# Attention and mixture-of-experts kernel: another order of the opening, with two heads' q and k stacks made by selector products

## The diff under test

Of the opening, k's first half is projected first, while x is normalized, and then q's. For heads 0 and 1 the stacks of 96 partitions are made by TensorE: 0/1 selectors (built by GpSimd out of the identity) multiply the three parts, and ScalarE copies the results to the places where the loads put them. Heads 2 and 3 of that group still come through DRAM, as do all later groups. The second half of k and all of v move to steps 2 to 14, among the units. The loads come in another order, with the adjacency in three pieces and every mask row in a buffer of its own; VectorE prepares two of the four mask rows. VectorE takes the Newton step of the inverse deviation from GpSimd, and the idle products ahead of the first score are left out.

```diff
-WARM = {"start": 24, "scores": 20, "norm": 12, "softmax": 0}
-
-
+WARM = {"start": 15, "norm": 12, "softmax": 0}
+
+
+BY_TENSOR = 2
+
+
+START = [(-15, "k", 0, "dve", 3), (-13, "xT", 0, "act", 4), (-13, "xT", 1, "act", 5), (-11, "q", 0, "dve", 6),
+         (-10, "sk", 0, "act", 3), (-9, "sk", 1, "act", 4), (-8, "q", 1, "dve", 0), (-7, "sq", 0, "act", 5),
+         (-6, "sq", 1, "act", 6)]
+START_LATER = [(2, "k", 1, "dve"), (5, "v", 0, "dve"), (8, "v", 1, "dve"), (11, "v", 2, "dve"), (14, "v", 3, "dve")]
...
+            def load_first_adj(i):
+                lo, hi = ((0, 1), (1, 2), (2, QT))[i]
+                sp.dma_start(am[0][:, lo:hi, :], adj.rearrange("(n p) k -> p n k", p=P)[:, lo:hi, :]).then_inc(s_adj0[i], 16)
...
             load_x(0)
+            sp.dma_start(wk[:, :, :], WkT.rearrange("(c p) f -> p c f", p=P)).then_inc(s_wk, 16)
             load_ctx(0)
-            for t, src in ((wq, WqT), (wk, WkT)):
-                sp.dma_start(t[:, :, :], src.rearrange("(c p) f -> p c f", p=P)).then_inc(s_w, 16)
             for i, src in enumerate((bq, bk)):
-                sp.dma_start(bqk[:, i, :], src.rearrange("(c p) -> p c", p=P), allow_slow_non_contiguous=True).then_inc(s_w, 16)
+                sp.dma_start(bqk[:, i, :], src.rearrange("(c p) -> p c", p=P), allow_slow_non_contiguous=True).then_inc(s_bqk, 16)
+            sp.dma_start(wq[:, :, :], WqT.rearrange("(c p) f -> p c f", p=P)).then_inc(s_w, 16)
+            for qt in range(2):
+                load_first_adj(qt)
+                load_mask(0, qt)
+            load_first_adj(2)
+            for qt in range(2, QT):
+                load_mask(0, qt)
             sp.dma_start(wv[:, :, :], WvT.rearrange("(c p) f -> p c f", p=P)).then_inc(s_wv, 16)
             sp.dma_start(bv_b[:, :], bv.rearrange("(a f) -> a f", a=1).to_broadcast([P, D])).then_inc(s_wv, 16)
-            load_adj(0)
-            for qt in range(2):
-                load_mask(0, qt)
             load_x(1)
...
                 if s == -1:
+                    store_parts(0, 1)
                     store_parts(0, 0)
-                    load_mask(0, 3)
-                    store_parts(0, 1)
                     for G in range(2):
                         load_qk(G)
...
+                lo_h = 0 if G else BY_TENSOR
+                sp.dma_start(qs[G % QK_RING][:, lo_h:4, :], q_d[b, 4 * g + lo_h:4 * g + 4].rearrange("h k d t -> (k d) h t")).then_inc(s_qkin[G % QK_RING], 16)
                 for lo, hi in PAIR_RUNS:
-                    src = k_d[b, 4 * g:4 * g + 4, 0:hi - lo].rearrange("h k d t -> (k d) h t")
-                    sp.dma_start(ks[G % QK_RING][DH * lo:DH * hi, :, :], src).then_inc(s_qkin[G % QK_RING], 16)
+                    src = k_d[b, 4 * g + lo_h:4 * g + 4, 0:hi - lo].rearrange("h k d t -> (k d) h t")
+                    sp.dma_start(ks[G % QK_RING][DH * lo:DH * hi, lo_h:4, :], src).then_inc(s_qkin[G % QK_RING], 16)
...
-                    if r == 1:
+                    if r == (16 if b == 1 else 1):
                         load_ctx(b)
...
+            for t in (sp[SP_RING - 4], sp[SP_RING - 3]):
+                i = pool.memset(t[:, :], 0.0)
+            link(i)
+            pool.wait_ge(s_ident, 1)
+            picked = ident[:, 0:BY_TENSOR * DH].rearrange("p (h d) -> p h d", d=DH)
+            for kind, (lo, hi) in enumerate(PAIR_RUNS):
+                pool.tensor_copy(selectors[0][:, kind, :, lo:hi, :], picked.unsqueeze(2).to_broadcast([P, BY_TENSOR, hi - lo, DH]))
+            for c, kind in enumerate(K_PART):
+                last = pool.tensor_copy(selectors[1][:, kind, :, c, :], picked)
+            last.then_inc(s_sel, 1)
...
-                link(pool.tensor_tensor(rs[:, 0, :], rs[:, 1, :], half[:, :], ALU.pow))
-                link(pool.tensor_tensor(rs[:, 2, :], rs[:, 0, :], rs[:, 0, :], ALU.mult))
-                link(pool.tensor_tensor(rs[:, 2, :], rs[:, 2, :], rs[:, 1, :], ALU.mult))
-                link(pool.tensor_scalar(rs[:, 2, :], rs[:, 2, :], -0.5, 1.5, ALU.mult, ALU.add))
-                pool.tensor_tensor(rs[:, 0, :], rs[:, 0, :], rs[:, 2, :], ALU.mult).then_inc(s_rstd, 1)
...
-                    for qt in range(QT):
+                    for qt in range(2):
                         build_am(0, qt)
...
+                if j.kind in ("sk", "sq"):
+                    i = act.activation((qs, ks)[j.kind == "sk"][0][:, j.i, :], m[0:6 * DH, :], ACT.Copy)
...
+            def first_am(qt):
+
+                m, signal, count = mask_place(0, qt)
+                dve.wait_ge(signal, count)
+                dve.wait_ge(s_adj0[2], 16)
+                link(dve.tensor_scalar(m[:, :], m[:, :].bitcast(I32), 0.0, MASKED, ALU.is_equal, ALU.mult))
+                dve.tensor_tensor(am[0][:, qt, :], m[:, :], am[0][:, qt, :], ALU.subtract).then_inc(s_am0, 1)
+
             def apply(n, b, t):
                 if t == 0:
                     dve.wait_ge(s_rstd, n + 1)
+                    link(dve.tensor_tensor(rs[:, 2, :], rs[:, 0, :], rs[:, 0, :], ALU.mult))
+                    link(dve.scalar_tensor_tensor(rs[:, 2, :], rs[:, 2, :], -0.5, rs[:, 1, :], ALU.mult, ALU.mult))
+                    link(dve.scalar_tensor_tensor(rs[:, 0, :], rs[:, 2, :], 1.5, rs[:, 0, :], ALU.add, ALU.mult))
...
-                    q, p = q32[n], parts[n]
-                    link(dve.tensor_copy(p[:, 0, :], q[:, :]))
+                    q, p, made = q32[n], parts[n], 3 * (n == 0)
+                    dve.tensor_copy(p[:, 0, :], q[:, :]).then_inc(s_parts0, 1)
+                    dve.wait_ge(s_parts0, made + 1)
                     link(dve.tensor_tensor(q[:, :], q[:, :], p[:, 0, :], ALU.subtract))
-                    link(dve.tensor_copy(p[:, 1, :], q[:, :]))
+                    dve.tensor_copy(p[:, 1, :], q[:, :]).then_inc(s_parts0, 1)
+                    dve.wait_ge(s_parts0, made + 2)
...
-                if s == -14:
-                    dve.wait_ge(s_w, 16 * 4)
-                    dve.wait_ge(s_wv, 16 * 2)
+                if s in (-11, -6):
+                    first_am(2 if s == -11 else 3)
+                if s == 0:
                     dve.wait_ge(s_setup, 3)
...
+                if G == 0 and h < BY_TENSOR and qt == 0:
+                    wait_job(pe, "sk", 0, h)
+                    wait_job(pe, "sq", 0, h)
+                if u == 4 * BY_TENSOR or (G and u % 16 == 0):
                     pe.wait_ge(s_qkin[G % QK_RING], 16 * 4 * (G // QK_RING + 1))
...
+                if kt == 0 and G % 4 == 0:
+                    wait_job(pe, "v", G // 4, 3)
...
-                    wait_job(pe, "xT", b, 1)
-                    pe.wait_ge(s_cin, 16 * (b + 1))
+                    if j.kind == "q":
+                        wait_job(pe, "xT", b, 1)
+                    else:
+                        pe.wait_ge(s_cin, 16 * (b + 1))
                     if b == 0 and i == 0:
-                        pe.wait_ge(s_w, 16 * 4)
+                        pe.wait_ge(s_w if j.kind == "q" else s_wk, 16)
...
+                if j.kind in ("sk", "sq"):
+                    n = int(j.kind == "sk")
+                    if j.kind == "sk" and i == 0:
+                        pe.wait_ge(s_sel, 1)
+                    for kind in range(3):
+                        if i == 0:
+                            pe.wait_ge(s_parts0, 3 * (n == 0) + kind + 1)
+                        last = pe.matmul(m[0:6 * DH, :], selectors[n][:, kind, i, :, :].rearrange("p c d -> p (c d)"), parts[n][:, kind, :],
+                                         start=(kind == 0), stop=(kind == 2))
...
-                if s == 0:
-                    keep_warm(WARM["scores"])
-                    pe.wait_ge(s_setup, 3)
-                    wait_job(pe, "v", 0, 3)
```

More of the change, by code:

```diff
@@ L57, with __init__ @@
 class Job:
-    def __init__(self, step, kind, b, i, engine, edge):
+    def __init__(self, step, kind, b, i, engine, edge, bank=None):
         self.first = step - (kind in "qk" and not edge)
         self.step, self.kind, self.b, self.i, self.engine = step, kind, b, i, engine
-        self.edge = edge
+        self.edge, self.bank = edge, bank
 def plan_jobs(B):
@@ L73, in plan_jobs @@
         at = BATCH_STEPS * (b - 1)
[L74 to L80, removed]
+        if b == 0:
+            jobs += [Job(step, kind, 0, i, engine, True, bank) for step, kind, i, engine, bank in START]
+            jobs += [Job(step, kind, 0, i, engine, False) for step, kind, i, engine in START_LATER]
+        else:
+            steps = (FIRST_PROJECTIONS if b == 1 else PROJECTIONS[:4]) + PROJECTIONS[4:]
+            kinds = [("xT", 0, "act"), ("xT", 1, "act"), ("q", 0, "dve"), ("k", 0, "dve"), ("q", 1, "dve"),
+                     ("k", 1, "dve"), ("v", 0, "dve"), ("v", 1, "dve"), ("v", 2, "dve"), ("v", 3, "dve")]
+            for step, (kind, i, engine) in zip(steps, kinds):
+                jobs.append(Job(at + step, kind, b, i, engine, False))
         last = b == B - 1
@@ L100, in plan_jobs @@
         j.done = done[j.engine]
```

(75 more changed lines are left out.)

## What the kernel has to compute

```python
def attention(query, key, value, adj, mask, Wq, bq, Wk, bk, Wv, bv, Wo, bo):   # H = 16 heads of D = 16
    Q, K, V = heads(query, Wq, bq), heads(key, Wk, bk), heads(value, Wv, bv)
    scores = jnp.einsum('bhqd,bhkd->bhqk', Q, K) / jnp.sqrt(jnp.float32(D))
    scores = scores + adj[None, None, :, :]
    scores = jnp.where(mask == 0, -jnp.inf, scores)
    weights = jax.nn.softmax(scores, axis=-1)
    out = jnp.einsum('bhqk,bhkd->bhqd', weights, V)
    return out.transpose(0, 2, 1, 3).reshape(b, s, E) @ Wo.T + bo

x = x + attention(layernorm(x), ctx, ctx, adj, mask, ...)   # x, ctx: 4 x 512 x 256
x = x + ffn(layernorm(x), ...)   # shared expert, and 16 experts that each take their 256 best tokens
```

## The kernel as it stood

| what | before |
|---|---|
| time, median of 3 | 794.88 us (794.34 to 795.16) |
| profiled execution | 795.88 us, its span 794.1 us |
| busy PE / DVE / ACT / POOL | 726.4 / 606.3 / 495.1 / 271.1 us |
| the chain that ended last | PE 72%, DVE 12%, issue 6% |
| opening: x lands, first q bias, first score product | 4.46, 17.25, 37.78 us |

### Its profile

One profiled execution on the slowest core, in us unless ns is written; L12 is line 12 of the kernel. 1 busy time (PEld: TensorE's weight loads), 2 busy tenths in 40 slices (PEclk: granted clock), 3 DMA queues, 4 the chain that ended last, 5 costly groups with the idle time before them and its releaser, 6 DMA issues.

```text
span 794.1 us, 15193 instructions
## 1 busy us (share of the span) xinstructions
PE 726.4 (91%) x5368; PEld 583.5 (73%) x5368; DVE 606.3 (76%) x1411; ACT 495.1 (62%) x834; POOL 271.1 (34%) x274
## 2 busy tenths in 40 slices
PE   7689999999999999998679787899999999999993
PEld 5455565657565656565568677899999999999993
DVE  2587897788788787873577962988888888888760
ACT  1087888877886889884224211666676676667651
POOL 5626713453163700102233323133333333333313
PEclk8979999999999999999799998999999999999997
DMA  6574526522441411002500003776767777777512
GB/s 218 150 245 104 151 62 160 142 67 61 147 131 44 120 41 40 28 1 80 186 0 28 27 28 120 238 208 191 212 195 207 214 208 204 199 213 203 159 40 26
DMA packets 78718, 101.22 MB, mean 127 GB/s; under 512 B 5696, under 2 KB 55616, under 8 KB 78656
## 3 DMA queue, kind: packets, MB, share of 16 engines
q1 hardware_dynamic: 72512, 92.05, 38.7%
q0 software_dynamic: 6144, 8.39, 6.1%
HBM read 82.59 MB, written 17.83 MB: 126 GB/s over the span
## 4 chain that ended last, share of the span: by engine, by line
PE 72%; DVE 12%; issue 6%; POOL 3%; DMA 2%; ACT 2%; SPq 1%; DVEq 0%; ACTq 0%; POOLq 0%
PE ps_t L1175 9%; PE ps_u L1184 7%; PE ps_t L1240 7%; PE ps_t L1241 6%; PE ps_t L1242 6%; PE ps_s L1165 5%; PE ps_s L1358 4%; PE ps_s L1360 4%; PE ps_s L1359 4%; DVE sp L879 2%; PE ps_m L1204 2%; DVE pt L887 2%; PE ps_u L1240 2%; PE ps_u L1241 2%; PE ps_u L1242 2%
## 5 line engine op out<-in xcount | busy, mean ns | idle before, releaser
L716 ACT ACTIVATE sp<-sp,mn 128x512 f32<-128x512 f32 x256 | 180.2, 720 | 73.4 <-DVE mn L879 72.1
L879 DVE CUSTOM_DVE_ANT_0 sp<-ps_s,am 128x512 f32<-128x512 f32 x256 | 171.7, 686 | 59.9 <-PE ps_s L1165 59.2
L1175 PEld LDWEIGHTS ps_t<-ident,sp 128*128 128x128 f32 x1024 | 125.8, 142 | 52.9 <-issue 25.5
L1175 PE MATMUL ps_t<-ident,sp 128*128 128x128 f32 x1024 | 157.6, 277 | 7.4 <-DVE pt L887 3.2
L1240 PE MATMUL ps_t<-x_hi,w_hi 128*128 128x256 f32 x384 | 110.6, 288 | 2.9 <-DVE x_lo L1103 2.9
L1241 PE MATMUL ps_t<-x_lo,w_hi 128*128 128x256 f32 x384 | 107.9, 281 | 0.0
L1242 PE MATMUL ps_t<-x_hi,w_lo 128*128 128x256 f32 x384 | 107.7, 281 | 0.0
L1165 PE MATMUL ps_s<-ks,qs 96*128 96x512 bf16 x256 | 99.6, 390 | 3.7 <-DMA ks<-k_parts 3.3
L723 ACT ACTIVATE pt<-ps_t 128x512 f32<-128x512 f32 x160 | 93.6, 585 | 9.3 <-PE ps_u L1184 8.8
L687 POOL DMA_INDIRECT xg<-xn_rows,idx x32 | 37.8, 1182 | 174.1 <-DVE wt L1098 169.1
L846 ACT ACTIVATE gl<-ps_t 128x256 f32<-128x256 f32 x96 | 36.8, 383 | 70.2 <-PE ps_t L1242 69.4
(11 more groups left out here) (214 smaller groups left out, 1559.6 us busy)
## 6 DMA issues: line engine op xcount, KB each, us to landing
raw<-in_WgT SPq DMA_DIRECT2D x32, 512.0 KB, 4.0
raw<-in_WuT SPq DMA_DIRECT2D x32, 512.0 KB, 3.7
wd<-in_WdT SPq DMA_DIRECT2D x32, 512.0 KB, 4.4
q_stacks<-parts SPq DMA_DIRECT2D x48, 128.0 KB
qs<-q_stacks SPq DMA_DIRECT2D x16, 384.0 KB, 4.6
am<-in_adj SPq DMA_DIRECT2D x4, 1024.0 KB, 7.3
mk<-in_mask SPq DMA_DIRECT2D x16, 256.0 KB, 6.3
k_parts<-parts SPq DMA_DIRECT2D x24, 128.0 KB
```

Of the source, the lines that this page charges most:

```text
L716: act.activation(sp[u % SP_RING][:, :], sp[u % SP_RING][:, :], ACT.Exp, bias=mn[:, u % SP_RING:u % SP_RING + 1], scale=-1.0).then_inc(s_ex ...
L879: dve.tensor_tensor_reduce(sp[u % SP_RING][:, :], ps_s[u % 3][:, :], am[b % 2][:, qt, :], 1.0, LARGEST, ALU.add, ALU.min, mn[:, u % SP_RIN ...
L1175: i = pe.transpose(ps_t[s % 3][:, P * qt:P * qt + P], sp[(4 * h + qt) % SP_RING][:, P * kt:P * kt + P], ident[:, :])
```

## Forecast, written ahead of the run

Latency was taken to bind, not an engine: scores wait for q and k parts to go through DRAM and back. Unit 8 9.4 us earlier, less 2.8 for v, nets 6.6, giving 788.3 us, range 784.5 to 792.3.

## Measured

The edit saved 1.1% of the run time.

The changed kernel takes 786.82 us (median of 4, 783.29 to 789.2) against 795.02 us of the kernel before on the same chip (median of 4, 794.34 to 796.59): 0.9889 of the time, interval 0.986 to 0.9918. The profiled execution took 786.11 us, its span is 784.3 us. One execution of the kernel before, beside the experiments, took 1029.93 us at a granted clock of 0.647 and is left out of every comparison.

A forecast was written before the change was run, and what follows sets the result against it.

The forecast's parts named there:

- First score at about 22 us: Opening, heads 0 and 1: with stacks from selector products and ScalarE copies, the first score comes some 15 us earlier.
- q's parts at about 20: Opening: with k ahead, q's parts were expected at about 20 us, against 21.74 before.
- the feared case: Opening: mask rows and lowered TensorE clock delay q's parts to 26 us, unit 8 to 40.3; time 796.4 us.
- Unit 8 at 34.3 us: First unit of head 2, through DRAM: 20 + 3.8 + 4.6 + 5.9 us, about 9.4 earlier than 43.75.
- 8.4 had been summed: Trip of q's parts, heads 2 and 3: six stores issue in 3.8 us, then land 4.6 later.
- 2.8 us given back by the v products: Steps 5 to 14: three of four v products, 3.72 us of TensorE in all, stand behind the stall, costing about 2.8.
- The rest should shift: All work behind the opening: expected earlier by the net 9.4 - 2.8 = 6.6 us.

## Afterwards

### Why the prediction was nearly right in its sum, and which steps of it were off

The forecast was 788.3 us and a gain of 6.6; measured are 786.82 us and a gain of 8.2 (0.9889 of the time).

The main cause is the one forecast: the opening waits for q's parts to go to DRAM and back, and the change both shortens that trip and fills it. The starts of the score units show it in two shares. The rest of the new order alone (k first, so that k's stores no longer stand behind q's and q's parts come earlier), with the selector products left out and v and k's second half put back ahead of the first score, brings unit 40 forward by 5.8 us and the last unit by 3.8. Selectors and later v together add 4.7 at either place (10.5 and 8.5 with both). In these unit starts they pay only as a pair: at unit 40, with v behind the first scores but no selectors the advance was 2.0 us, and the kernel took 796.0 us against 794.8 before; with selectors but v ahead it was 6.2 and 788.2 us. The selectors make eight units to run in the wait, and the later v keeps their way free; without the later v the selectors add 0.4 us to the order's 5.8, and without the selectors the later v takes 3.8 from it. Part of the 3.8 may be the clock's, as TensorE then idles 16.45 us and starts the units at a granted clock of 0.50.

Where the trip got shorter can be read off the traces. The first load is issued 5.9 us earlier (26.05 against 31.96). Of these, 2.0 lie ahead of q's first store: q's projection took 1.98 us at a granted clock of 1.00, instead of 3.75 at 0.50, where TensorE had idled 2.43 us ahead of it; now it makes k's first half there. The other 3.9 lie between first store and first load, 6.3 us instead of 10.2: six issues stand there instead of ten, and the last landing takes 3.25 us instead of 4.55. No run separates k's place from the other changes of the order.

Point by point:

- **First score at about 22 us, q's parts at about 20.** Near: 20.94 and 19.72. Of the feared case, a lowered TensorE clock at q's projection and VectorE's mask rows ahead of q's parts, the first didn't come: the clock is 1.00 in the first 20 us. The second cost 0.7 us: with the first of these mask rows moved behind q's parts, q's stores began that much earlier.
- **Unit 8 at 34.3 us, as the trip takes what it took before.** The step that failed, by 3.5 us: unit 8 came at 30.84. Of these, 0.3 are q's parts. The stores' way to the first load's issue took 26.05 - 19.72 = 6.33 us where 8.4 had been summed: one issue was counted twice, since the landing is counted from the start of the last one, and that landing took 3.25 us, not 4.55. From the load's issue to the score product of unit 8 it took 4.4 us instead of 5.9, for half as many heads (with four heads, in the two kernels without selectors, 5.8). VectorE's pass, at which units are counted, starts 0.4 us behind the product, which the sum left out.
- **2.8 us given back by the v products behind the wait.** The size was near, 2.4 us between units 8 and 40, but that is luck in part: 0.5 of them are TensorE's wait for the next batch's context at unit 26, and part of the rest ran at a lowered clock. With the first of VectorE's mask rows moved behind q's parts the clock stayed at 1.00 there, and the same three v products gave back only 1.1 us between units 8 and 16, where the kernel after gave back 1.9.
- **"The rest should shift" by the net of these.** Wrong: the prediction passed over the Newton step, which the diff puts on VectorE for every normalization. Its three small operations put 0.59 us into VectorE's row; at three of the six normalizations among the units behind the opening the advance fell by just that, and in all from 10.5 us at unit 40 to 8.5 at the end. With the step back on GpSimd the advance stayed at 9.25 to 9.27 from unit 16 to the last.

The two misses have opposite signs (3.5 us too little won, 2.0 too little lost); that the sum came near is luck to that extent.

A cost that the new chain shows: one of the casts of q's parts takes 1.25 us on it, and the same cast of k's parts 0.43. It starts at 16.54 us, while GpSimd adds a mask row from 16.23 to 17.49. The Trainium skill says on the page "SBUF — State Buffer", section "SBUF: two separate sides", that GpSimd and VectorE, the latter in a mode that uses both its ports or with two SBUF inputs, share one pair of ports under an exclusive lock held for a whole instruction. The trace agrees here, in that this cast ends at 17.78, 0.3 us behind GpSimd's row; with VectorE's first mask row moved behind q's parts it again ended 0.3 us behind that row (17.08 against 16.80). It doesn't agree for k's cast, which ran from 11.09 to 11.52 us inside another GpSimd operation, the compare of a mask row from 10.19 to 12.19, and took its 0.43 us all the same; there the measurement decides.

### What to carry to other kernels

Where a tile waits for a trip through DRAM, count the trip from the last issue that is in its way, and look for work that needs only what is already on the chip; but clear the way of that work too, as selectors and later v were worth 4.7 us of advance together, and 0.4 and -3.8 us singly. Compare two traces by the start of the same unit all the way through: an advance that falls in equal steps names its cause by the size of the step. Small operations moved to a full engine for the sake of one early use can be paid at every later use, here 2.0 us in all; move them for that one use alone.

### What the runs showed of the hardware that was not expected

**TensorE's clock was lowered behind the wait for the loads in two of three profiles.** The windows around unit 8 (start and end, length in us, busy us and instructions of PE, PEld, DVE, ACT and POOL, granted clock, DMA share, GB/s) of the kernel after, of the one with the later Newton steps put back on GpSimd, and of the one with VectorE's first mask row moved behind q's parts:

```profile
30.40:32.00 1.60, 1.58 (x8) 1.40 (x9) 1.04 (x3) 0.42 (x1) 1.46 (x3) 0.79 1.17 207
32.00:34.00 2.00, 2.00 (x8) 1.36 (x8) 0.80 (x3) 0.36 (x2) 1.53 (x2) 0.50 0.75 190
34.00:36.00 2.00, 2.00 (x13) 1.69 (x12) 2.00 (x10) 1.34 (x3) 0.00 (x0) 0.81 0.55 193
```

```profile
30.40:32.00 1.60, 1.20 (x5) 1.01 (x6) 0.56 (x1) 0.00 (x0) 1.54 (x2) 0.50 1.18 161
32.00:34.00 2.00, 2.00 (x7) 1.43 (x6) 0.48 (x3) 0.72 (x1) 1.31 (x2) 0.50 0.68 188
34.00:36.00 2.00, 2.00 (x9) 1.54 (x8) 1.57 (x5) 0.83 (x2) 0.00 (x0) 0.50 0.55 192
```

```profile
30.40:32.00 1.60, 1.60 (x12) 1.27 (x11) 1.12 (x6) 0.72 (x1) 1.46 (x3) 1.00 1.08 185
32.00:34.00 2.00, 1.83 (x12) 1.24 (x10) 2.00 (x9) 1.33 (x3) 0.96 (x1) 1.00 0.58 194
34.00:36.00 2.00, 2.00 (x13) 1.17 (x12) 1.69 (x9) 2.00 (x4) 1.27 (x2) 1.00 0.55 192
```

TensorE had idled 3.27, 3.88 and 2.38 us ahead of unit 8. The clock is 0.50 (1.2 GHz) from 32 to 34 us in the first, 0.50 throughout in the second and 1.00 throughout in the third, and from unit 8 to unit 16 it took 12.3, 13.4 and 11.4 us. So in these three a load that let unit 8 start 1.1 or 1.7 us later was paid again behind it, by 0.8 and 2.0 us; this is where the kernel with the Newton step on GpSimd had won less by unit 16. The Trainium skill, "TensorE: Matmul & The Clock Gate", section "What's actually happening", says that the throttled clock is the default and that activity releases it. These rows agree: 0.50 behind the two longer idle stretches and 1.00 again under steady work.

A lowered clock did not cost everywhere. The kernel before had it too, behind 3.32 us of idling ahead of its first score:

```profile
40.00:43.00 3.00, 2.99 (x9) 1.52 (x9) 3.00 (x12) 3.00 (x6) 0.56 (x1) 0.50 0.55 184
```

VectorE was busy without a gap there. With the selectors left out and v back ahead of the first score the clock was 0.50 from 36 to 40 us as well, VectorE was again busy without a gap, and the advance stayed at 5.9 us from unit 1 to 12. So the lower clock cost where v's products stand among the units and VectorE waits for TensorE.

**A transfer's place in the queue became the next limit.** The context of the next batch is now issued behind the adjacency (1024 KB), two mask rows (256 KB each) and x (512 KB), as its buffer is in use until v is done. It took 10.72 us to land, and at most 5.5 us before, where it was issued ahead of them. TensorE waited 0.5 us for it in the kernel after, and 1.5 us in the one with the mask row behind q, whose units were earlier. Of the 1.9 us by which the latter was ahead at unit 16, 0.9 were left behind this wait; another order of these loads was not tried.
